# Routing order, six-deep expert rings, a spread shared expert, and early first keys of the second attention layer

## What was changed

In the first attention VectorE does a batch's routing norm at the top of its iteration instead of behind `first_pass` 0 and the residual, takes the logits out of PSUM ahead of `normalise`, and starts `first_slots` one iteration earlier. The row ring goes from four to six and the weight ring from eight to six. The shared expert leaves its place ahead of the experts: its four groups are put between expert pairs, one stage at a time, from pair 2 on, six pairs to a group. GpSimd ends the expert phase without a drain. The second attention's first keys and values, and the weight sums, are issued ahead of its loop.

```diff
--- before.py
+++ after.py
@@ -134,7 +134,7 @@
             ge(pe, L.sem("roped"), L.at("roped", turn("k", p + 1)))
             ge(pe, L.sem("squared"), L.at("squared", turn("k", p + 1)))
         elif L.shared_kv:
-            ge(pe, L.sem("k_ready"), L.at("k_ready", p))
+            ge(pe, L.sem("k_ready"), L.at("k_ready", max(p, 1)))
         else:
             ge(pe, L.sem("v_ready"), L.at("v_ready", p))
         ge(pe, L.sem("xnT_ready"), L.at("xnT_ready", p))
@@ -154,7 +154,7 @@
         if L.rope:
             ge(pe, L.sem("roped"), L.at("roped", turn("q", p)))
             ge(pe, L.sem("squared"), L.at("squared", turn("q", p)))
-        else:
+        elif not (L.shared_kv and p == 0):
             ge(pe, L.sem("q_ready"), L.at("q_ready", p + 1))
         of_pair = m.ctxT[:, 2 * p:2 * p + 2, :]
         if L.causal and p == 2:
@@ -340,6 +340,9 @@
         pe.matmul(O[:, 0:D], m.attT[:, b % 2, :], m.wo[L][:, :], start=not L.causal, stop=True)\
           .then_inc(L.sem("output_ready"), 1)
 
+    if L.shared_kv:
+        keys(0)
+        values(0)
     for k in range(-5, B + (4 if L.routed else 2)):
         passes(k, 0, k + 1, 0)
         L.of_batch(k - 2, output)
@@ -349,7 +352,8 @@
             L.of_pair(k + 2, head_scales, "q")
         else:
             L.of_pair(k + 3, rows)
-            L.of_pair(k + 2, keys)
+            if not (L.shared_kv and k == -2):
+                L.of_pair(k + 2, keys)
         if L.routed:
             within(k - 3, route_transpose, (k - 3) % 2, pe, m, s)
         passes(k, 1, k + 1, 1)
@@ -370,7 +374,8 @@
             L.of_pair(k + 5, square_sums, "k")
         else:
             L.of_pair(k + 3, queries)
-        L.of_pair(k + 2, values)
+        if not (L.shared_kv and k == -2):
+            L.of_pair(k + 2, values)
         L.of_batch(k + 1, max_rows)
         if L.routed:
             within(k - 4, route_keys, (k - 4) % 2, pe, m, s)
@@ -559,15 +567,16 @@
             dve.wait_ge(s("rest_loaded"), 16 * 2)
         row_stats(dve, m, b, s("x_stats_ready"))
 
+    if L.shared_kv:
+        weights_sums(dve, m, s)
+        values(0)
     for k in range(-8, B + (4 if L.routed else 2)):
+        if L.routed:
+            within(k - 3, route_norm, (k - 3) % 2, dve, m, s)
         L.of_batch(k + 1, first_pass, 0)
         L.of_batch(k - 2, residual)
         if L.shared_kv:
-            if k == -6:
-                weights_sums(dve, m, s)
             within(k + 5, combine_stats, dve, m, s)
-        if L.routed:
-            within(k - 3, route_norm, (k - 3) % 2, dve, m, s)
         if L.rope:
             L.of_batch(k + 6, norm)
             L.of_pair(k + 5, roped, "k")
@@ -578,21 +587,23 @@
             L.of_batch(k + 1, first_pass, 2)
             L.of_batch(k + 1, first_pass, 3)
         L.of_batch(k + 1, max_pieces)
+        if L.routed:
+            within(k - 3, route_take_logits, dve, m, s)
         if L.rope:
             L.of_pair(k + 3, scaled, "k")
             L.of_pair(k + 4, variances, "q")
         L.of_batch(k - 1, normalise)
         if L.rope:
             L.of_pair(k + 5, variances, "k")
-        L.of_pair(k + 2, values)
+        if not (L.shared_kv and k == -2):
+            L.of_pair(k + 2, values)
         if L.routed:
             L.of_batch(k + 6, input_stats)
             L.of_batch(k + 5, norm)
-            within(k - 3, route_take_logits, dve, m, s)
             within(k - 4, route_weights, (k - 4) % 2, dve, m, s)
             within(k - 3, route_pick, (k - 3) % 2, dve, m, s)
-            if B - 2 <= k < B + 2:
-                first_slots(dve, m, s, range(2 * (k - B + 2), 2 * (k - B + 3)))
+            if B - 3 <= k < B + 1:
+                first_slots(dve, m, s, range(2 * (k - B + 3), 2 * (k - B + 4)))
         if L.shared_kv:
             L.of_batch(k + 5, norm)
 
@@ -1433,7 +1444,7 @@
 
 
 PAIR = 2 * CAP
-ROW_RING, W_RING, OUT_RING, GATHER_RING = 4, 8, 4, 3
+ROW_RING, W_RING, OUT_RING, GATHER_RING = 6, 6, 4, 3
 ROW = D + 2 * E
 TOKENS = B * T
 KEYED = float(2 * TOKENS)
@@ -1586,51 +1597,46 @@
 
 
 
-def shared_vector(dve, nc, m, s):
...
+SHARED_FIRST, SHARED_STEPS = 2, 6
+
+
+def shared_step(p, stage, f, *args):
+
+    q, at = divmod(p - SHARED_FIRST, SHARED_STEPS)
+    if 0 <= q < QUADS and at == stage:
+        f(q, *args)
+
+
+def shared_products(q, pe, m, s):
+    rhs = m.xnT_all[:, 4 * q:4 * q + 4, :].rearrange("d b t -> d (b t)")
+    ge(pe, s("sh_added"), q)
+    pe.matmul(m.pX[0][0:F, 1, :], m.sh_in[:, 0:F], rhs, start=True, stop=True)
+    pe.matmul(m.pX[1][0:F, 1, :], m.sh_in[:, F:2 * F], rhs, start=True, stop=True).then_inc(s("sh_product"), 1)
+
+
+def shared_silu(q, act, m, s):
+    act.wait_ge(s("sh_product"), q + 1)
+    act.activation(m.sh_gate[q % 2][:, :], m.pX[0][0:F, 1, :], ACT.Silu).then_inc(s("sh_silu"), 1)
+
+
+def shared_hidden(q, dve, m, s):
+    dve.wait_ge(s("sh_silu"), q + 1)
+    dve.tensor_tensor(m.sh_hidden[q % 2][:, :], m.sh_gate[q % 2][:, :], m.pX[1][0:F, 1, :], ALU.mult)\
+       .then_inc(s("sh_hidden"), 1)
+
+
+def shared_output(q, pe, m, s):
+    pe.wait_ge(s("sh_hidden"), q + 1)
+    for i in range(4):
+        t = pe.matmul(m.pX[0][:, 1, D * i:D * i + D], m.sh_hidden[q % 2][:, T * i:T * i + T], m.sh_out[:, :],
+                      start=True, stop=True)
+    t.then_inc(s("sh_output"), 1)
+
+
+def shared_add(q, dve, m, s):
+    dve.wait_ge(s("sh_output"), q + 1)
+    xq = m.x[:, 4 * q:4 * q + 4, :].rearrange("t b d -> t (b d)")
+    dve.tensor_tensor(xq, xq, m.pX[0][:, 1, :], ALU.add).then_inc(s("sh_added"), 1)
 
 
 
@@ -1673,8 +1679,8 @@
         pool.wait_ge(s(f"r_stored{j}"), 16 * (B // 2))
     pool.wait_ge(s("tables_filled"), 2 * 16)
     pool.wait_ge(s("e_halves"), 3)
-    for p in range(-3, PAIRS):
-        in_pairs(p + 3, gather)
+    for p in range(1 - ROW_RING, PAIRS):
+        in_pairs(p + ROW_RING - 1, gather)
         in_pairs(p, scatter)
 
 
@@ -1713,6 +1719,8 @@
         in_pairs(p, hidden)
         in_pairs(p + 1, first)
         in_pairs(p, second)
+        shared_step(p, 0, shared_products, pe, m, s)
+        shared_step(p, 2, shared_output, pe, m, s)
 
 
 def experts_scalar(act, nc, m, s):
@@ -1735,6 +1743,7 @@
         in_pairs(p + 2, rows)
         in_pairs(p, hidden)
         in_pairs(p + 1, gate)
+        shared_step(p, 1, shared_silu, act, m, s)
 
 
 def experts_vector(dve, nc, m, s):
@@ -1759,6 +1768,8 @@
     for p in range(-1, PAIRS):
         in_pairs(p + 1, hidden)
         in_pairs(p, scale)
+        shared_step(p, 1, shared_hidden, dve, m, s)
+        shared_step(p, 3, shared_add, dve, m, s)
 
 
 
@@ -1773,7 +1784,8 @@
 
 
 def combine_total(b, pool, m, s):
-    pool.wait_ge(s(f"loaded{b % GATHER_RING}"), 16 * (PAIRS // W_RING + b // GATHER_RING + 1))
+    weights = len(range(b % GATHER_RING, PAIRS, W_RING))
+    pool.wait_ge(s(f"loaded{b % GATHER_RING}"), 16 * (weights + b // GATHER_RING + 1))
     g = m.gathered[:, b % GATHER_RING, :, :]
     for n in (4, 2, 1):
         pool.tensor_tensor(g[:, 0:n, :], g[:, 0:n, :], g[:, n:2 * n, :], ALU.add)
@@ -2109,7 +2121,8 @@
                     pool.tensor_scalar(table[:, side, :], table[:, side, :], m.norm_w[:, 2 * c + side:2 * c + side + 1],
                                        None, ALU.mult)
             experts_gpsimd(pool, nc, m, s)
-            phase_end(pool, s, 2)
+            pool.sem_inc(s("phases_ended"), 1)
+            pool.wait_ge(s("phases_ended"), 4 * 2)
             attention_gpsimd(pool, nc, m, s, L1)
             phase_end(pool, s, 3)
             ffn_gpsimd(pool, nc, m, s, F1)
@@ -2139,7 +2152,6 @@
             dve.wait_ge(s("inputs_ready"), 1)
             dve.tensor_copy(m.wk_spread[:, :].rearrange("c (h d) -> c h d", d=DH),
                             m.wkv[L1][:, 0:DH].unsqueeze(1).to_broadcast([D, H, DH]))
-            shared_vector(dve, nc, m, s)
             experts_vector(dve, nc, m, s)
             phase_end(dve, s, 2)
             attention_vector(dve, nc, m, s, L1)
@@ -2177,7 +2189,6 @@
             attention_scalar(act, nc, m, s, L0)
             phase_end(act, s, 1)
             act.wait_ge(s("inputs_ready"), 1)
-            shared_scalar(act, nc, m, s)
             experts_scalar(act, nc, m, s)
             phase_end(act, s, 2)
             attention_scalar(act, nc, m, s, L1)
@@ -2202,7 +2213,7 @@
             attention_tensor(pe, nc, m, s, L0)
             phase_end(pe, s, 1)
             pe.wait_ge(s("inputs_ready"), 1)
-            shared_tensor(pe, nc, m, s)
+            slots_tensor(pe, m, s)
             experts_tensor(pe, nc, m, s)
             phase_end(pe, s, 2)
             attention_tensor(pe, nc, m, s, L1)
```

## The computation

```python
x = x + causal_attention(layernorm(x), ctx)            # 16 heads of 8
xn = layernorm(x).reshape(2048, 128)
probs = softmax(xn @ router_w.T)                       # 64 experts
topk_w, topk_ids = top_k(probs, 8); topk_w /= topk_w.sum(-1)
# each expert takes its first 64 tokens, in token order
g, u = x_buf[e] @ w_gate[e], x_buf[e] @ w_up[e]        # 128 -> 96
y[e] = (silu(g) * u) @ w_down[e]                       # 96 -> 128
routed = sum over a token's experts of y * topk_w
shared = (silu(xn @ ws_gate) * (xn @ ws_up)) @ ws_down # for every token
x = x + routed + shared
x = x + local_attention(layernorm(x), ctx)             # keys, values: one head of 8, from ctx alone
```

## Baseline

| | before |
|---|---|
| time, median of 3 runs | 1392.91 us (1388.08 to 1397.39) |
| profiled execution, time / span | 1383.41 us / 1381.7 us |
| busy in the span: PE, PEld, DVE, ACT, POOL | 66%, 47%, 56%, 28%, 28% |

### One profiled run, no edit

How to read it: one execution, slowest core, us unless ns; L and a number is a source line. 1 busy time by engine, 2 the same in 40 slices (tenths; PEclk the granted TensorE clock), 3 DMA queues, 4 the chain that set the end, 5 groups by cost and what they waited for, 6 DMA issues and landing times.

```text
span 1381.7 us, 29022 instructions
## 1 busy us (share of the span) xinstructions
PE 906.4 (66%) x10959; PEld 643.3 (47%) x10959; DVE 774.1 (56%) x2322; ACT 399.6 (29%) x885; POOL 389.7 (28%) x421
## 2 busy tenths in 40 slices
PE   3876776345444399999995457888665787582313
PEld 1555555223222267777774235777523766430001
DVE  2667675563222335544432773788667278758564
ACT  1333332111111023322310661434265533151000
POOL 2222221013454612551002417777001033300000
PEclk9889786555555569999966555899956555596555
DMA  6900000003441411101000000000000000000001
GB/s 185 347 28 13 9 14 9 13 19 95 125 129 52 151 33 33 33 3 63 3 2 1 0 1 1 2 3 3 2 0 1 1 1 0 0 1 0 0 0 31
DMA packets 37149, 48.62 MB, mean 35 GB/s; under 512 B 5494, under 2 KB 27096, under 8 KB 37020
## 3 DMA queue, kind: packets, MB, share of 16 engines
q1 hardware_dynamic: 33162, 40.25, 9.4%
q0 software_dynamic: 2560, 6.30, 1.5%
q10 hardware_dynamic: 1298, 0.32, 0.1%
HBM read 33.22 MB, written 13.63 MB: 34 GB/s over the span
## 4 chain that ended last, share of the span: by engine, by line
PE 42%; DVE 29%; issue 9%; DVEq 7%; ACT 4%; DMA 4%; POOLq 3%; POOL 2%; ACTq 0%; PEldq 0%; PEld 0%; SPq 0%
PE pX L256 9%; PE pO L329 8%; DVE mx L529 4%; PE pS L241 4%; DMA region<-token_rows,e_token 3%; PE pS L1229 2%; DVE region L1262 2%; DVE region L1260 2%; PE pX L275 1%; DVE amax L803 1%; PE pO L949 1%; PE pS L1078 1%; PE pS L230 1%; DVE bn L602 1%; DVE rden L547 1%
## 5 line engine op out<-in xcount | busy, mean ns | idle before, releaser
L529 DVE TENSOR_REDUCE mx<-pS 128x8 f32<-128x1024 f32 (+1 forms) x128 | 139.4, 1089 | 163.9 <-PE pS L241 99.8
L610 POOL TENSOR_TENSOR rstd<-var,minus_half 128x1 f32<-128x1 f32 (+1 forms) x96 | 54.3, 567 | 371.9 <-DVE var L606 310.8
L427 ACT ACTIVATE probs<-pX 128x1024 f32<-128x1024 f32 x96 | 98.3, 1024 | 133.8 <-PE pX L275 133.6
L256 PE MATMUL pX<-qT,region 32*64 32x128 f32 (+1 forms) x1024 | 94.4, 315 | 6.6 <-ACT probs L427 6.6
L246 PE MATMUL pS<-keys,qT 32*128 32x128 f32 x1024 | 94.4, 335 | 0.0
L256 PE MATMUL pX<-qT,keys 32*128 32x128 f32 x1024 | 91.8, 329 | 3.8 <-ACT probs L427 3.6
L256 PEld LDWEIGHTS pX<-qT,keys 32*128 32x128 f32 x1024 | 77.6, 226 | 27.3 <-issue 23.8
L246 PEld LDWEIGHTS pS<-keys,qT 32*128 32x128 f32 x1024 | 79.7, 232 | 2.6 <-issue 2.5
L256 PEld LDWEIGHTS pX<-qT,region 32*64 32x64 f32 (+1 forms) x1024 | 66.2, 181 | 30.2 <-issue 28.0
L241 PE MATMUL pS<-region,qT 32*128 32x192 f32 x512 | 75.8, 399 | 5.9 <-DVE mx L529 5.5
L547 DVE RECIPROCAL rden<-pO 128x128 f32<-128x128 f32 x48 | 45.9, 957 | 59.5 <-PE pO L329 59.3
(11 more groups left out here) (383 smaller groups left out, 2254.7 us busy)
## 6 DMA issues: line engine op xcount, KB each, us to landing
region<-experts_dram SPq DMA_DIRECT2D x32, 320.0 KB, 3.1
token_results<-zeros SPq DMA_DIRECT2D x1, 8192.0 KB
region<-token_results SPq DMA_DIRECT2D x16, 512.0 KB, 3.3
token_rows<-region SPq DMA_DIRECT2D x16, 128.0 KB, 1.7
process_w<-processT_dram SPq DMA_DIRECT2D x1, 2048.0 KB
out_dram<-x SPq DMA_DIRECT2D x1, 1024.0 KB, 5.1
x<-x_dram SPq DMA_DIRECT2D x1, 768.0 KB, 8.6
ctxT<-ctxT_dram SPq DMA_DIRECT2D x1, 768.0 KB, 10.5
```

Of the source, the lines that this page charges most:

```text
L256: pe.matmul(out, k, m.qT[at, p % 2, b % 2, :], start=j == 0, stop=False)
L427: act.activation(out, m.pE[:, :, :], ACT.Exp, scale=scale).then_inc(L.sem("exp_done"), 1)
L529: dve.tensor_reduce(out, src, AX.X, ALU.max).then_inc(L.sem("maxed"), 1)
L610: pool.tensor_tensor(m.rstd[:, b, :], m.var[:, b, :], m.minus_half[:, 0:1], ALU.pow).then_inc(ready, 1)
```

## On the chip

The kernel now needs 5.0% less time.

The changed kernel takes 1320.74 us, median of four runs (1308.92 to 1327.9), against 1390.49 us before (1378.69 to 1397.39, four runs): ratio 0.950, 95% interval 0.940 to 0.960. The profiled execution has a span of 1326.2 us against 1381.7 us, 55.5 us less.

The account below looks back on a forecast made before the run. The prediction took four serial stretches on the path that sets the end as touched: 24 (first attention) + 32 (experts with shared expert) + 3.5 (phase's end) + 4 (early keys), about 63 us less, giving 1332 us, range 1312 to 1360.

Parts of the forecast that it names:

- Experts: Expert pairs: six row buffers let gathers run ahead, so GpSimd's issuing sets 2.66 us a pair instead of 3.8; 37 us less.
- The weight ring: Expert pairs, counter-case: six weight buffers or DMA latency hold pairs at 3.8 us; with other failures, time ends near 1395 us.
- Shared expert: Ahead of the pairs: leaving lets them start about 9 us earlier, but its matrix work between pairs loses 14 us.
- First attention: TensorE's waits for routing norm and logits shrink as both VectorE operations move ahead; 2 us in each of 12 iterations, 24 us.
- VectorE's own row of work: First attention: normalise, routing weights, top 8 and first reduction then close the loop, so not all of TensorE's wait comes back.
- The phase's end: End of the expert phase: GpSimd's wait of 6.5 us shrinks to the landing of the last scatter; 3.5 us gained.
- Early keys: Start of the second attention: keys and values of the first pair leave the path between 469.4 and 473.7 us; 4 us.

## Looking back

### Why the prediction was right, and where its terms were not

The prediction was 1332 us in a range of 1312 to 1360, by a sum of 63 us (63 off 1392.91 is 1330; the other 2 us are not accounted for). The time is 1320.74 us, and the changed part of the trace is 58.6 us shorter. The main cause of the gain is the ring of six row buffers in the expert pairs: with four put back alone, the kernel took 1363.14 us instead of 1320.74, and the stretch from first gather to last scatter 132.2 us instead of 88.8. That the sum came out near is in part luck, because the errors of its terms cancel: the experts gave 18 us more than forecast, the other three terms together 23 us less. (Third scores below are the third group of score products of the second attention, a mark that all traces have; the combine is GpSimd's sum of each token's eight results ahead of that attention.)

- Experts. Predicted 37 us from the ring, because a gather was issued too late and six buffers would leave only GpSimd's issuing of 2.66 us a pair. The mechanism was right: gathers and scatters alternate at 2.65 us in the changed kernel, TensorE's wait for gathered rows fell from 61.3 to 20.0 us and GpSimd's for VectorE's results from 60.8 to 6.8 us. The ring measured 43.4 us. With six buffers GpSimd still waited in places; with eight the stretch was 83.8 us, the sum of its own 64 issues. The weight ring, cut from eight to six, did not hold the pairs at their old pace, as they ran at GpSimd's.
- Shared expert. Predicted 9 us gained in front and 14 us lost between the pairs, 5 us lost in all. This term was mis-sized: with the shared expert put back in front and all else as changed the stretch was 93.2 us instead of 88.8, so the spread gains 4.4 us. With GpSimd setting the pace, TensorE's added work cost the pairs little: GpSimd waited for it in two places, 1.08 and 1.15 us instead of 0.3. Ring and shared expert together were forecast at 32 us and are 50.2.
- The higher granted clock of the pairs (0.79 of full speed against 0.50 before), which the prediction did not foresee, is not the cause of the pairs' pace: with the shared expert in front it was 0.57, and the 32 scatters took 77.9 us against 78.2. Whether it helped the spread work to fit in was not tried.
- First attention. Predicted 24 us, 2 us in each of 12 iterations; measured 8.1. With the old order put back alone (and the choice of tokens started as late as before) the phase ended at 283.51 us again instead of 275.11, and the kernel took 1329.68 us. The prediction named VectorE's own row of work as what would close the loop, but charged it 28.5 of the 52.5 us that TensorE waited; that size failed, and with it the step that the norm, at the top of the iteration, is ahead of what delays it. TensorE's wait for the logits, 24.8 us, went, but its wait for the norm grew from 27.7 to 38.7 us, and 8.2 us came for the first reduction. The trace shows what the norm then stood behind. In 7 of 12 iterations VectorE itself had to wait before the norm, 4.0 us in all: the norm writes one of two row buffers, and the store that frees it starts only when the routing weights of the iteration before are done and takes 1.7 us to land. In the other five VectorE came to it straight from the top 8 or the choice of tokens of the iteration before. The prediction has no term for that buffer. These causes are read from the trace; no run with a third buffer or a shorter row of work shows what they cost.
- The phase's end. Predicted 3.5 us gained, because only the landing of the last scatter would be left of GpSimd's drain; measured 1.3 us lost: from last scatter to the first batch's last addition 12.61 us before (444.12 to 456.73) and 13.96 after (385.92 to 399.88). The first load of results did start 4.0 us sooner behind the last scatter (2.4 us instead of 6.4). But the 5.4 us that the first drain (GpSimd's wait for its own earlier work) takes behind indirect DMAs went to the combine's first drain, behind the first load instead of ahead of it. With a drain alone put in again, behind GpSimd's signal that it ended the phase and ahead of its wait for the others, the time from last scatter to third scores was 30.1 us instead of 34.7, and the gap in the combine was gone.
- Early keys. Predicted 4 us; from the first batch's last addition to the third scores 22.52 us before and 20.77 after, so at most 1.8. The first scores do start 0.47 us behind the copy of the queries, at 412.16, but VectorE reduces them at 416.77 only: the norm of a later batch stands ahead in its order and waits for GpSimd, which is still adding up results. That part is read from the trace, and was not tried alone.

Of the 69.7 us between the medians, 58.6 are found in the changed part of the two traces. The rest lies within the spread: the code behind the third scores is the same in every kernel here, and took from 884.9 us (shared expert in front) to 910.6 us (row ring of eight).

### What to carry to other kernels

Where a gather's buffer comes free only by the result of a pair some steps back, count the cycle: issue, landing, compute and scatter over the number of buffers. While that is longer than the issuing engine's own two operations, buffers are worth more than moving work on the compute engines: here 43.4 us against 4.4. An estimate from these runs: with four buffers a pair took 132.2 / 32, 4.1 us, so a buffer's cycle was some 16.5 us; over six that is 2.75 us a pair, just above GpSimd's 2.65, and over eight 2.1, below it. Measured were 88.8 us and 83.8 us for the 32.

An operation moved to the top of an iteration has only been moved behind the end of the last one on its engine; look at what that engine does just ahead of it, and at when the buffer that it writes comes free. And a drain taken out may leave its cost to the next one, as here 5.37 of the 6.50 us came back: place it where the engine has to wait for something else.

### What the runs showed of the hardware

- The first drain of GpSimd behind a row of indirect DMAs cost about 5.4 us wherever it stood: 5.37 us in the combine after, 5.35 us behind the phase's signal, where row and gap together are 6.47 us, against 6.50 us for the drain at the phase's end before. Later drains of the combine left gaps of 0.12 us, and the drain at the end of the second attention, with no indirect DMA in its phase, took 0.58 us.
- Indirect gathers landed later in the denser stretches, but not by their traffic alone: 2.8 us in the median before, at 111 GB/s; 3.4 us with the shared expert in front, at 174 GB/s; 4.2 us after, at 175 GB/s. A gather brings 128 KB (128 rows of 1 KB). The Trainium skill, DMA: Bandwidth & Descriptors, section "Anatomy of one DMA — SWDGE (gpsimd) path", fits a DMA issued from GpSimd as 2.0 us and its bytes over 436 GB/s, 2.3 us as an estimate; the trace has more in each of these kernels, and it decides.
- TensorE's granted clock in the pairs was 0.79 of full speed in the mean with the shared expert spread among them and 0.57 with it ahead of them (TensorE busy 63.13 of 82.3 us and 57.83 of 80.5 us). With it spread, but four row buffers, the mean was 0.57 too (busy 77.30 of 124.3 us). These are means of two levels: in the changed kernel 313 to 318 us ran at 1.00 (2.4 GHz) and 373 to 378 us at 0.50 (1.2 GHz); with the shared expert ahead, 320 to 355 us ran at 0.50 throughout.
